# The first attention's maximum pass: pairs of key tiles compared by ScalarE and VectorE in place of one wide VectorE reduction

### Which function is being tuned?

```python
kp = jnp.einsum('bsd,ed->bse', k, Wk)
qp = jnp.einsum('bsd,ed->bse', q, Wq) + bq
scores = jnp.einsum('bqd,bkd->bqk', qp, kp) * scale
probs = jax.nn.softmax(scores, axis=-1)
```

### Which lines change?

The 12 chunks become 6 spans of eight 128-key tiles. One entry is one query tile against one span. TensorE writes two banks for it: the scores of the four even tiles (from `ctx_r`) and the differences of the four odd tiles from the even tiles before them (from `dc_hi`). ScalarE keeps the positive part of the differences in SBUF; VectorE adds it to the even scores and takes the maximum, in one instruction. As even + max(odd - even, 0) is max(even, odd), 1,024 keys are covered. Four entries are in flight. GpSimd makes all of `diff` and `dc_hi` first and `dc_lo` after that, and TensorE waits for the two chunks of `dc_hi` of each span. The tail of 260 keys is still reduced by VectorE, two banks at a time. The loops over chunks were hardware loops and are now written out.

```diff
@@ GpSimd
-            for c in range(KCH):
-                ... diff of chunk c
-                step(pool.tensor_copy(g.dc_hi[:, at:at + width], diff[:, 0:width]))
-                step(pool.tensor_tensor(g.dc_lo[:, at:at + width], diff[:, 0:width],
+                first = max(at, P)
+                step(pool.tensor_tensor(diff[:, first:at + width], g.ctxT[:, first:at + width],
+                                        g.ctxT[:, first - P:at + width - P], ALU.subtract))
+                step(pool.tensor_copy(g.dc_hi[:, at:at + width], diff[:, at:at + width]))
+            for c in range(KCH):
+                at, width = c * BANK, chunk_width(c)
+                step(pool.tensor_tensor(g.dc_lo[:, at:at + width], diff[:, at:at + width],
                                         g.dc_hi[:, at:at + width].bitcast(F32), ALU.subtract))
@@ VectorE
-            max_blocks(None, dve, banks, qp, g.ctx_r, maxbuf, full, empty, QT)
-            dve.wait_ge(empty, 2 + (CHUNKS + 1) * 2)
+            for e in range(QT * SPANS):
+                d, blk = divmod(e, QT)
+                dve.wait_ge(risen, e + 1)
+                dve.tensor_tensor_reduce(out=rise[:, e % 4, :], in0=banks[:, 2 * (e % 4), :], in1=rise[:, e % 4, :],
+                                         scale=1.0, scalar=-3.0e38, op0=ALU.add, op1=ALU.max,
+                                         accum_out=maxbuf[:, blk, d:d + 1]).then_inc(found, 1)
+            for i in range(4):
+                dve.wait_ge(full, QT * SPANS + i + 1)
+                dve.tensor_reduce(maxbuf[:, 2 * i:2 * i + 2, SPANS:SPANS + 1], banks[:, 2 * i:2 * i + 2, 0:CHUNK_TAIL],
+                                  AX_X, ALU.max).then_inc(found, 1)
+            dve.wait_ge(found, QT * SPANS + 4)
@@ ScalarE
+            for e in range(QT * SPANS):
+                act.wait_ge(full, e + 1)
+                act.activation(rise[:, e % 4, :], banks[:, 2 * (e % 4) + 1, :], ACT.Relu).then_inc(risen, 1)
@@ TensorE
-            max_blocks(pe, None, banks, qp, g.ctx_r, maxbuf, full, empty, QT)
+            for e in range(QT * SPANS):
+                d, blk = divmod(e, QT)
+                if blk == 0:
+                    pe.wait_ge(dc_step, 1 + 2 * (2 * d + 2))
+                if e >= 4:
+                    pe.wait_ge(found, e - 3)
+                for j, x in enumerate((g.ctx_r, g.dc_hi)):
+                    tiles = x[:, 2 * d * BANK:2 * (d + 1) * BANK].rearrange("p (a two k) -> p a two k", a=4, two=2)
+                    last = pe.matmul(banks[:, 2 * (e % 4) + j, :].rearrange("p (a k) -> p a k", a=4),
+                                     qp[:, blk * P:(blk + 1) * P], tiles[:, :, j, :], start=True, stop=True)
+                last.then_inc(full, 1)
+            for i in range(4):
+                pe.wait_ge(found, QT * SPANS - 3 + i)
+                ... two matmuls of 260 columns each, into banks 2i and 2i + 1
+                last.then_inc(full, 1)
```

More of the change, by code:

```diff
@@ L110, in transpose_tiles @@
     last.then_inc(done, 1)
[L113 to L145, removed]
 def prepare(core, g):
@@ L159, in prepare @@
         qp = core.sb("qp0", [P, NQ], F32R, ctx=ctx)
-        maxbuf = core.sb("maxbuf0", [P, QT, CHUNKS + 1], ctx=ctx)
+        maxbuf = core.sb("maxbuf0", [P, QT, SPANS + 1], ctx=ctx)
         negmax = core.sb("negmax0", [P, QT], ctx=ctx)
         neg_pad = core.sb("neg_pad0", [P, QT, DH], ctx=ctx)
-        diff = core.sb("diff", [P, BANK], ctx=ctx)
+        diff, rise = core.sb("diff", [P, NK], ctx=ctx), core.sb("rise_a", [P, 4, BANK], ctx=ctx)
         banks = core.psum("banks_a", [P, 8, BANK], ctx)
@@ L173, in prepare @@
         wk_ready, ctx_ready, dc_step = core.sem("wk_ready"), core.sem("ctx_ready"), core.sem("dc_step")
-        full, empty = core.sem("max_full_a"), core.sem("max_empty_a")
+        full, risen, found = core.sem("max_full_a"), core.sem("risen_a"), core.sem("max_found_a")
         neg_ready, neg_psum = core.sem("neg_ready_a"), core.sem("neg_psum_a")
@@ L271, in _ @@
             pe.wait_ge(ctx_ready, 1)
-            max_blocks(pe, None, banks, qp, g.ctx_r, maxbuf, full, empty, QT)
+            for e in range(QT * SPANS):
[11 more added lines that the diff above has]
+                pe.wait_ge(found, QT * SPANS - 3 + i)
+                for blk in (2 * i, 2 * i + 1):
+                    last = pe.matmul(banks[:, blk, 0:CHUNK_TAIL], qp[:, blk * P:(blk + 1) * P],
+                                     g.ctx_r[:, CHUNKS * BANK:NK], start=True, stop=True)
+                last.then_inc(full, 1)
             pe.wait_ge(neg_ready, 1)
```

### What did one profiled run look like?

How to read it: one execution, slowest core, us unless ns; L and a number is a source line. 1 busy time by engine, 2 the same in 40 slices (tenths; PEclk the granted TensorE clock), 3 DMA queues, 4 the chain that set the end, 5 groups by cost and what they waited for, 6 DMA issues and landing times. The chain is left out here.

```text
span 2416.5 us, 37994 instructions
## 1 busy us (share of the span) xinstructions
PE 2304.9 (95%) x12683; PEld 1239.7 (51%) x12683; DVE 1802.8 (75%) x3165; ACT 1550.3 (64%) x2182; POOL 1026.2 (42%) x901
## 2 busy tenths in 40 slices
PE   5899798989999999999999999999999999999996
PEld 2688696545444444444444444444444444444445
DVE  7788614777887888787878888888788878876663
ACT  0377334757776777677767777777677677765551
POOL 5100011005454445454455454545445545557880
PEclk8899899979999999999999999999999999999997
DMA  1000114520000000000000000000000000000002
GB/s 69 0 1 1 55 43 152 216 103 14 14 14 16 23 18 12 17 24 14 14 17 23 19 12 19 23 14 16 14 23 19 12 24 18 14 16 27 18 7 87
DMA packets 81755, 75.04 MB, mean 31 GB/s; under 512 B 4856, under 2 KB 65048, under 8 KB 81184
## 3 DMA queue, kind: packets, MB, share of 16 engines
q1 hardware_dynamic: 81568, 72.67, 9.2%
HBM read 41.71 MB, written 30.95 MB: 30 GB/s over the span
## 5 line engine op out<-in xcount | busy, mean ns | idle before, releaser
L1282 POOL TENSOR_TENSOR den<-den,p_ring 128x416 f32<-128x416 f32 (+1 forms) x800 | 949.3, 1190 | 825.2 <-ACT p_ring L1443 825.2
L1443 ACT ACTIVATE p_ring<-banks_d 128x1024 f32<-128x1024 f32 (+1 forms) x816 | 827.7, 1022 | 145.2 <-PE banks_d L1303 112.8
L1551 DVE TENSOR_TENSOR den<-den,p_ring 128x608 f32<-128x608 f32 (+1 forms) x800 | 824.6, 1041 | 39.4 <-ACT p_ring L1443 35.0
L1317 PE MATMUL banks_d<-p_ring,v 128*64 128x512 f32 (+1 forms) x3264 | 827.1, 610 | 0.0
L1527 DVE CUSTOM_DVE_ANT_0 rise<-banks_d,rise 128x512 f32<-128x512 f32 x672 | 462.3, 688 | 244.2 <-PE banks_d L1340 240.7
L1453 ACT ACTIVATE rise<-banks_d 128x512 f32<-128x512 f32 x672 | 401.4, 597 | 232.1 <-PE banks_d L1340 231.4
L1303 PE MATMUL banks_d<-q,kk 64*128 64x512 f32 x3264 | 533.4, 402 | 0.0
L1303 PEld LDWEIGHTS banks_d<-q,kk 64*128 64x128 f32 x3264 | 300.0, 186 | 99.8 <-ACT p_ring L1443 29.2
L1317 PEld LDWEIGHTS banks_d<-p_ring,v 128*64 128x64 f32 (+1 forms) x3264 | 182.8, 135 | 320.4 <-issue 238.6
L1303 PE MATMUL banks_d<-q,kl 64*128 64x512 f32 x1632 | 327.2, 391 | 0.0
L1340 PE MATMUL banks_d<-ahead,q 64*128 64x512 f32 x1344 | 305.9, 444 | 6.4 <-DVE q L1540 3.0
(11 more groups left out here) (251 smaller groups left out, 2224.0 us busy)
## 6 DMA issues: line engine op xcount, KB each, us to landing
v_scratch<-v_stage SPq DMA_DIRECT2D x100, 256.0 KB, 2.0
v<-v_scratch SPq DMA_DIRECT2D x96, 256.0 KB
o_scratch<-o_raw SPq DMA_DIRECT2D x8, 512.0 KB, 4.1
o_all<-o_scratch SPq DMA_DIRECT2D x8, 512.0 KB, 7.4
up<-in_c_fc SPq DMA_DIRECT2D x8, 256.0 KB, 2.8
down<-in_c_proj SPq DMA_DIRECT2D x8, 256.0 KB, 3.2
ctxT<-in_ctxT SPq DMA_DIRECT2D x1, 1602.0 KB, 11.8
ctxT<-in_ctxT SPq DMA_DIRECT2D x1, 1600.0 KB, 8.3
```

What stands on the lines that cost most here:

```text
L1282: pool.tensor_tensor(acc, acc, new, ALU.add).then_inc(den_pool, 1)
L1317: last = pe.matmul(o_banks[rows, h, :], v[0:keys, ci % VRING, t % 4, rows], p_ring[0:keys, G % RING, head * BANK:(head + 1) * BANK], start ...
L1443: act.activation(p_ring[0:keys, G % RING, :].rearrange("p (b n) -> p b n", b=2), s_banks[0:keys, 2 * h:2 * h + 2, :], ACT.Exp, scale=scale ...
L1551: dve.tensor_tensor(acc, acc, new, ALU.add).then_inc(den_vector, 1)
```

### How long did it take before?

| what | value |
| --- | --- |
| median of three runs | 2415.89 us |
| profiled execution: its own time, its span | 2418.18 us, 2416.5 us |
| last maxima reduced (VectorE, L238) | starts at 83.93 us |
| `shift` stored (ScalarE, L252) | starts at 88.16 us, 1.02 us |
| last GpSimd instruction of the block (L212) | 67.29 us, 0.74 us |
| 26.4 to 84.4 us: VectorE, TensorE, GpSimd, ScalarE busy | 56.22, 39.06, 38.81, 0.00 us |
| granted TensorE clock, 26.4 to 84.4 us | 0.76 |
| ScalarE `rise` activation in the 16-head part (L1453) | 597 ns each, 128x512 |

### What was expected?

VectorE was taken to bound 25 to 84 us; 31.3 + 35 + 3.3 = 69.6 us against 83.93, 14 us less, taken as 13.5 for possible GpSimd delay. Predicted 2402.5 us, range 2399 to 2409.5.

### Faster or slower?

New time over old: 0.9919, so faster.

The changed kernel takes 2395.97 us (median of four runs, 2394.39 to 2402.16) against 2415.61 for the kernel before: ratio 0.9919, 95% interval 0.9898 to 0.9941. That is 19.6 us less (14 to 25 by the interval), where 13.4 were forecast, and 3 us under the low end of the range.

The account below looks back on a forecast made before the run.

Parts of the forecast that it names:

- VectorE bound, and the gain comes off the end one for one: Between 25 and 84 us VectorE's 24 wide reductions, 53.4 us, set the pace; time saved there shortens the kernel equally.
- A first wait for two chunks of dc_hi: At the pass's start, a new cost: first matmul at 29.4 us, first fused instruction at about 31.3.
- 0.73 us an entry, 35 us for 48: The maximum pass's 48 entries: VectorE 33 us, TensorE 0.5 to 0.9 us an entry, perhaps binding for part.
- the gain could fall to 7 us if the clock stayed at half speed: In the maximum pass, TensorE at half speed: 48 entries at 0.87 us take 42 us.
- Later spans have slack on GpSimd: In spans after the first, GpSimd needs 4.1 us each, against 5.8 us of entries.
- GpSimd and VectorE holding each other up in SBUF: During the pass: might cost a microsecond; if GpSimd's 43 us doubled, about 2438 us; chance of slower 0.04.
- The tail of 3.3 us: After the 48 entries, the tail was put at 3.3 us before the last maxima at 69.6 us.

### Why the gain was larger than predicted

**The main cause.** The maximum pass is bound by VectorE, and the change nearly halves its time per key. An entry is one query tile against 1,024 keys. Before, each of VectorE's 24 wide reductions did the work of two entries, and they started on average 2.23 us apart (the first at 27.63 us, the last at 79.03), 1.12 us an entry; now an entry costs one fused instruction (add, then maximum), and those start every 0.61 us. The 48 entries went from 54 to 30 us. With everything else of the change kept, and only the pairing with ScalarE taken out, so that VectorE reduced both banks itself, an entry took 1.133 us, the last maxima came 23.4 us later than in the changed kernel, and the kernel took 2420.44 us, ratio 1.0016 to the one before. With the pairing it is 0.9919. TensorE's granted clock was recorded as 1.00 with and without the pairing, so it is not what separates the two. The pairing is worth some 23 us, and the new wait for `dc_hi` takes 3 to 4 of them back.

By the times alone the gain is known only to 14 to 25 us. The trace shows the miss more sharply: the last maxima were forecast at 69.6 us and started at 63.92.

**VectorE bound, and the gain comes off the end one for one: right, with little room left.** The last maxima moved from 83.93 to 63.92 us, `shift` by 19.7 us and the time by 19.6. But the block also waits for GpSimd, which ends `dc_lo` at 68.15 us, 1.3 us before `shift` is complete. When VectorE's fused instruction was cut to half its columns, the last maxima came 5.8 us earlier still and the next block only 1.3 us, because GpSimd worked on until 67.95 us; that one execution took 2398.66 us, no less than the changed kernel.

**A first wait for two chunks of dc_hi: right.** The prediction had TensorE at 29.4 us and VectorE at 31.3; they started at 29.45 and 31.31.

**0.73 us an entry, 35 us for 48: this step failed.** The prediction gave VectorE 0.69 us an entry (33 us for 48) and TensorE 0.5 to 0.9, let TensorE bind for part of the pass and took 0.73; how that figure comes about it does not say. Measured were (61.38 - 31.31) / 48 = 0.626 us, 30.1 us where 35 were taken; that is 5 of the 6 us missed. Two errors are in it.

First, VectorE's part was priced by the length of the fused instruction, 688 ns. What counts is the distance from one start to the next, and VectorE starts the next one before the last one's recorded end: 611 ns apart, 29.3 us for 48, which is 3.7 us less. This stood in the trace of the kernel before, in its 16-head maxima:

```profile
418.93 0.68 DVE L1052 CUSTOM_DVE_ANT_0 rise<-banks_m,rise 128x512 f32<-128x512 f32 x1
419.54 0.08 DVE L1052 DVE_READ_ACCUMULATOR2_ANT maxbuf<- 128x1 f32 x1
419.54 0.69 DVE L1052 CUSTOM_DVE_ANT_0 rise<-banks_m,rise 128x512 f32<-128x512 f32 x1
```

The wide reductions of the old pass overlap in the same way, 2.28 us long and here 2.20 us apart:

```profile
49.98 2.28 DVE L134 TENSOR_REDUCE maxbuf<-banks_a 128x2048 f32 x1
52.18 2.28 DVE L134 TENSOR_REDUCE maxbuf<-banks_a 128x2048 f32 x1
```

The Trainium skill's page "Vector Engine (DVE) Microarchitecture Reference", section "Measured stream behaviour on trn2", gives 1.0417 ns a column plus about 75 ns for each instruction after overlap; an estimate from it is 608 ns for 512 columns and 1,142 for 1,024. The traces agree, with 611 and 1,133.

Second, 2 us were added to VectorE's 33 for a TensorE that might run at half speed, with the old pass's granted clock of 0.76 in view. Only the first three entries were 0.86 us apart, while matmuls still came every 0.43 us, and that cost 0.7 us. From 33.4 us on matmuls could come every 0.23 us, so two take 0.46, less than VectorE's 0.61.

**That the gain could fall to 7 us if the clock stayed at half speed: it did not occur.** Nothing ran the whole pass at half speed. The first entries, with matmuls every 0.43 us, were 0.86 us apart, close to the 0.87 taken. As a stand-in, each matmul was made twice at the full clock: four of 0.23 us gave 0.93 us an entry, the last maxima came only 3.7 us earlier than in the kernel before, and the kernel took 2412.77 us, ratio 0.9980, a gain of 0.2%. At 0.61 us an entry TensorE has 0.15 us of slack, which is all that keeps it from binding.

**Later spans have slack on GpSimd: right, and only through the new order.** A span takes GpSimd 4.1 us against 4.9 of VectorE's. With `dc_lo` put back between the chunks a span took 6.8 us, TensorE stood still for 2.1 us ahead of each of the last four, the last maxima came 9.5 us later and the kernel took 2406.45 us, ratio 0.9945.

**GpSimd and VectorE holding each other up in SBUF: it did not happen.** The 0.8 us taken off the gain for it were not needed. GpSimd's subtraction took 1,286 ns beside the fused instructions and 1,291 before, and its work ended at 68.15 us, where it had ended at 68.03.

**The tail of 3.3 us** took 2.5. With the 0.8 us deducted for GpSimd, this makes up the rest.

### What carries over to other kernels?

Price a chain of like instructions by the distance between their starts, read where two of them stand next to each other with no wait between, and not by the length of one: at 512 columns the two differ by a ninth. Where either of two engines may bind, work each out and say which one the new pattern meets; a granted clock read under one pattern of matmuls need not hold under the next, as 0.76 before and 1.00 after show. When work is moved so that an engine nearly idle before is now ahead of the bound one, check its pace per unit as well as its first delivery: here the order of GpSimd's instructions alone was worth 9.5 of the 20 us by which the last maxima moved. And look at who ends the block next: GpSimd now ends 1.3 us before the maxima's last step, so that a still faster VectorE would give about a microsecond and no more until GpSimd's work is moved or cut.

### What was not expected of the hardware?

Two passes with the same number of matmuls in a microsecond had different granted clocks. Before, TensorE issued four matmuls for each reduction, every 2.23 us on average, with idle gaps of up to 1.1 us, and the granted clock went up and down; busy time by stretch of the kernel before:

```profile
50.00:62.00 12.00, 6.78 (x24) 4.04 (x24) 12.00 (x7) 0.00 (x0) 11.19 (x12) 1.00 0.00 0
62.00:70.00 8.00, 6.58 (x14) 3.48 (x12) 7.93 (x4) 0.00 (x0) 5.58 (x7) 0.57 0.00 0
70.00:76.00 6.00, 3.56 (x12) 2.02 (x12) 6.00 (x4) 0.00 (x0) 0.00 (x0) 1.00 0.00 0
```

With VectorE reducing two banks at a time the same matmuls came two by two every 1.13 us, with gaps of 0.4 us, and the granted clock was recorded as full from 30 to 75 us. It gained nothing there, as VectorE was the bound. Each pass was read in one execution, and why the clock differs was not tried.

With VectorE's instruction halved, ScalarE worked through 512-column activations at 0.49 us each although the record of one lasts 0.63 us there: its instructions overlap like VectorE's. In the changed kernel its row had no idle time either, at 0.60 us each, and yet it was not at its limit.
